# A GNN kernel: GpSimd's two kinds of copies, together ahead of the gathers or apart

### What is the reference?

```python
q, k, v = (x @ Wq + bq), (x @ Wk + bk), (x @ Wv + bv)      # 8 heads of 32
time_diff = edge_time - node_time[dst]
time_features = stack([sign(time_diff), log1p(abs(time_diff) / 3600)])
scores = einsum('ehd,ehd->eh', q[dst], k[src]) * scale + time_features @ Wt + bt
alpha = softmax(scores, axis=0)                             # over all edges
out = segment_sum(alpha[..., None] * v[src], dst, n) @ Wo + bo
x = layernorm(x + out)
...                                                         # three more layers
```

### What does the change do?

In GpSimd's loop, `record(e, m)` and `pool_a(e, m, recorded=True)` become one call `pool_a(e, m)` at the head of the turn, which makes the record copy itself, waits for it and for the buffer, and issues the 4 gathers. `fill` and its wait follow, ahead of `write`. The instructions of each kind stay the same in number.

```diff
                     with e.Fori(0, NM // U) as i:
                         for u in range(U):
                             m = Macro(i, u + AHEAD + START)
-                            record(e, m)
+                            pool_a(e, m)
                             fill(e, i, u)
                             have_rows(e, i, u)
-                            pool_a(e, m, recorded=True)
                             write(e, u)
```

### What did one profiled run look like?

The page is one execution under the profiler, slowest core; times in us unless marked ns, Lnnn a source line. Parts: engine busy times, 40 slices in busy tenths (PEclk is TensorE's granted clock), DMA queues, the critical chain, the costliest instruction groups (busy, mean ns, idle before and its releaser), DMA issues. The chain is left out here.

```text
span 8561.5 us, 123520 instructions
## 1 busy us (share of the span) xinstructions
PE 5857.4 (68%) x26338; PEld 3653.9 (43%) x26561; DVE 5929.0 (69%) x16480; ACT 2381.8 (28%) x6577; POOL 5989.8 (70%) x6230
## 2 busy tenths in 40 slices
PE   5100056666666666599999996999999998555554
PEld 2000034444444444344444454666666665334433
DVE  7000068888888888688888877999999998322224
ACT  0000033333333333233333332444444443000000
POOL 4777767777777777588888872666666665777773
PEclk8555567767667777799999998999999999777776
DMA  2000033333333334233323352444444444333344
GB/s 87 19 1 1 1 100 104 104 104 104 104 104 104 104 104 104 57 86 84 85 84 85 85 68 78 125 125 125 125 126 126 125 125 95 113 104 105 104 103 52
DMA packets 406142, 779.80 MB, mean 91 GB/s; under 512 B 195939, under 2 KB 225357, under 8 KB 405197
## 3 DMA queue, kind: packets, MB, share of 16 engines
q0 software_dynamic: 279488, 712.60, 32.2%
q1 hardware_dynamic: 126348, 64.59, 2.7%
HBM read 736.75 MB, written 40.07 MB: 91 GB/s over the span
## 5 line engine op out<-in xcount | busy, mean ns | idle before, releaser
L1874 POOL DMA_INDIRECT gat<-y,rec_sb_s x892 | 1188.9, 1333 | 294.3 <-issue 268.8
L982 POOL DMA_INDIRECT gat<-kv,rec_sb_d x896 | 872.5, 974 | 412.7 <-issue 205.5
L1421 POOL DMA_INDIRECT gat<-kv,rec_sb_s x900 | 861.7, 957 | 415.1 <-issue 313.8
L2142 POOL DMA_INDIRECT gat<-x,rec_sb_d x892 | 847.5, 950 | 313.1 <-issue 263.2
L1616 DVE TENSOR_REDUCE small<-ps 128x2 f32<-128x1024 f32 x884 | 1040.6, 1216 | 0.4 <-PE ps L1484 0.3
L2157 PE MATMUL ps<-gat,oh 128*128 128x256 f32 x1760 | 651.5, 536 | 507.0 <-DMA gat<-x,rec_sb_d 386.5
L434 POOL DMA_INDIRECT rec_d<-small x784 | 768.9, 981 | 326.2 <-issue 246.9
L1915 PE MATMUL ps<-big,oh 128*128 128x512 f32 x1760 | 944.8, 635 | 0.0
L489 POOL DMA_INDIRECT rec_s<-wts,rows x770 | 759.4, 986 | 234.6 <-issue 234.6
L1017 PE MATMUL ps<-work,oh 128*128 128x128 bf16 x896 | 99.2, 240 | 1179.9 <-DVE oh L1179 1178.7
L1028 PE MATMUL ps<-qz,work 128*128 x1792 | 750.3, 591 | 143.9 <-issue 143.9
(11 more groups left out here) (281 smaller groups left out, 13521.7 us busy)
## 6 DMA issues: line engine op xcount, KB each, us to landing
gat<-kv,rec_sb_s POOLq DMA_INDIRECT x900
gat<-kv,rec_sb_d POOLq DMA_INDIRECT x896
rec_sb_s<-rec_s SPq DMA_DIRECT2D x448, 32.0 KB, 2.2
gat<-y,rec_sb_s POOLq DMA_INDIRECT x892
gat<-x,rec_sb_d POOLq DMA_INDIRECT x892
rec_d<-small POOLq DMA_INDIRECT x784
rec_s<-wts,rows POOLq DMA_INDIRECT x770, 2.6
rec_s<-gat SPq DMA_DIRECT2D x4, 1808.0 KB, 16.8
```

The costliest lines, as they stand in the source:

```text
L982: e.indirect_dma_start(out=gat[:, m.u, q, :], out_offset=None, in_=table, in_offset=bass.IndirectOffsetOnAxis(ap=r_sb[:, m.u, q, 0:1].bitc ...
L1421: e.indirect_dma_start(out=gat[:, m.u, q, :], out_offset=None, in_=table, in_offset=bass.IndirectOffsetOnAxis(ap=r_sb[:, m.u, q, 0:1].bitc ...
L1874: e.indirect_dma_start(out=rows_y[m.u][:, q, :], out_offset=None, in_=y1, in_offset=bass.IndirectOffsetOnAxis(ap=r_sb[:, m.u, q, 0:1].bitc ...
L2142: e.indirect_dma_start(out=gat[:, m.u, q, 0:D], out_offset=None, in_=x3, in_offset=bass.IndirectOffsetOnAxis(ap=r_sb[:, m.u, q, 0:1].bitca ...
```

### How long did it take before?

| What | Before |
|---|---|
| median of 3 runs | 8569.61 us |
| profiled execution: time, span | 8563.33 us, 8561.5 us |
| busy share of the span: PE, DVE, ACT, POOL | 68%, 69%, 28%, 70% |
| first attention: first and last gather (L982) start | 1109.9 us, 3484.3 us |
| gathers (L982), busy, mean | 896, 872.5 us, 974 ns |
| scatters by source (L489), busy, mean | 770, 759.4 us, 986 ns |
| VectorE idle ahead of L1313, 1300 to 3300 us | 207.5 us in 47 cases |

### What did the forecast say?

The prediction took GpSimd to bound the first attention layer: 2.17 to 2.26 us against 1.67 us, so 0.50 to 0.59 us more per macro, 110 to 130 us over 220 macros, giving 8690 us, range 8650 to 8725 us.

### Did it help?

The edit cost 1.6% of the run time.

The kernel takes 8708.9 us after the change (median of 8 runs, 8703.08 to 8710.75) against 8567.29 us before (8 runs): 141.6 us more, ratio 1.0164, 95% interval 1.0153 to 1.0176.

What follows compares the result with a forecast made beforehand.

Steps and rivals of the forecast that it cites:

- The sum: GpSimd's loop, per macro: 1.03 us ahead of the gathers plus 1.14 to 1.23 us ahead of the scatters, against 1.67 us.
- GpSimd paces the layer: First attention layer, 220 macros: GpSimd sets the pace, every microsecond added lengthens the round; VectorE is close behind.
- The reason given for the 0.92 us: Between a scatter and the next gather: after three copies GpSimd stands 0.92 us until its own last copy is reported.
- The other side: Between gathers and scatters: running gathers hide the fill copies' wait, time stays about 8563 us; chance of within 0.2%: 0.05.

### Why was the prediction right?

The main cause of the 141.6 us is that GpSimd's loop now has two places per macro, not one, at which an indirect DMA waits for a copy made just ahead of it. Each such DMA starts 0.84 to 0.85 us after the copy's end. Before, the three copies stood together and one such wait, 0.92 us, covered them all. The second place costs 0.54 us more per macro, 119 us over 220 macros; a new gap of GpSimd's, 17 times in the layer, adds 23 us.

- *The sum.* Forecast were 1.03 us ahead of the gathers and 1.14 to 1.23 us ahead of the scatters, against 1.67 us in all before: 0.50 to 0.59 us per macro, 110 to 130 us over 220 macros, 8690 us. The profile shows 1.06 and 1.15 us, so 0.54 us and 119 us. The gap was not in the sum: 17 times, once in three rounds, the second scatter of a macro stood 1.68 us instead of 0.30 us, 23 us in all. 119 and 23 make 142 us; the layer grew by 138.9 us and the kernel by 141.6 us. The forecast time was 19 us low, and this gap, a term of the sum that was missing, is about the size of that miss.
- *GpSimd paces the layer, so what is added lengthens it.* Right for an addition: VectorE's idle time ahead of the one-hot matrices, which wait for the record copy, rose from 126.8 to 258.0 us, 131.2 us more. And with the three copies in one group and the gathers' wait at 0.85 us instead of 0.92 us, 0.07 us less per macro, the kernel took 20 us less. One more copy with its wait, put between gathers and scatters while the order of before was kept, cost 184 us. But GpSimd was not alone. With the record copied one macro ahead, so that no DMA had to wait for a fresh copy, GpSimd's round became shorter and the kernel took 8586.82 us, 15 us more than before: GpSimd then waited up to 4.3 us, and 105 of the 220 macros' gathers started just 0.81 us after VectorE had weighted the values that lay in their buffer. Before the change the two were almost level; the change moved GpSimd beyond VectorE.
- *The reason given for the 0.92 us, that GpSimd stands until its last copy is reported.* The number served, because in this change every such wait stands ahead of a DMA; the reason did not hold. With both waits ahead of the gathers, a copy that waited for the copy ahead of it started 0.19 us after it on the mean, and the kernel took 8609.59 us, 38 us more, not the 183 us of two full waits. A copy's completion is thus there within some 0.2 us; the other 0.65 us or so go by until an indirect DMA that had to wait starts. A DMA that doesn't wait starts 0.17 us behind a copy. That is what makes the place of the wait matter: what follows it decides its price.
- *The other side, that the gathers in the queue hide the wait behind the fill copies.* It did not come: 176 scatters in 2000 us waited 148.2 us, 0.84 us each. With the fill copies and the record copy in one group, and the fill's wait left behind the gathers, the same wait cost nothing and the kernel took 8551.21 us, ratio 0.9976 (0.9967 to 0.9986).

On the third point the Trainium skill, in Perfetto Trace Analysis, section on DMA instructions of GpSimd (SWDGE), says that the wait for the semaphores comes first, then the move to the cores that make the descriptors, and that the reported end is the end of the last core's descriptors. The trace agrees so far. After the change, GpSimd's queue runs the instruction that stands between the wait and the gathers (the counter, L980) at 2015.7 us, when the record copy ends (2015.71), and the gather starts at 2016.56: the wait is over at once, and the 0.8 us between stand in the profile as idle time. How they divide inside the chip, and whether the counter has a part in them, no run here shows.

### What carries over to other kernels?

Where an engine issues indirect DMAs in a saturated loop, count the places at which a DMA waits for something just made, not the waits or the copies: put the copies together, wait once, and let a second wait come after it, or be followed by a copy. Before you make an engine's round shorter, look at the engine that follows it; when the two are almost level, as here, shortening one gains little and lengthening it costs in full: 0.07 us less per macro gave 20 us, and an order meant to take out 0.56 us per macro gave nothing.

### What did the runs show that was not expected?

- A wait for GpSimd's own copy cost 0.16 to 0.27 us ahead of another copy and 0.81 to 0.94 us ahead of an indirect DMA, on the same engine. The price is not bound to GpSimd's own copy: a gather that waited for VectorE started 0.81 us after VectorE's end.
- In both kernels with such a wait ahead of the scatters a gap of 1.68 us came every three rounds ahead of the second scatter (17 times in each), and in the kernel before and the other three never. What it waits for, the profile does not show; it stays open.
- VectorE stands once per round of four macros, 4.3 to 4.7 us on the mean, in every kernel of this study, and in this gap the profile shows nothing that it still waits for: the TensorE products named are those of a later macro. TensorE works one macro ahead there: for the multiplication at 1989.72 us in the kernel before, the products that it reads were done at 1979.93 us, and in all 54 gaps of each kernel they were done more than 8 us ahead. The Trainium skill, in Runtime: NRT & Kernel Launch, section on instruction fetch mechanics, says that a taken branch to a page no longer at hand stops an engine until the page is fetched. The trace fits that in one point, one gap in each round of the loop; no run here shows that the fetch is the cause.
